# Gate weights of a mixture of experts turned by VectorE and four stores to DRAM instead of by TensorE

### What is the reference?

```
probs = softmax(x @ gate_w.T + gate_b)               # (32, 100, 8)
_, topi = top_k(probs, 2)
onehot = one_hot(topi, 8)
cw = einsum('bske,bsk->bse', onehot, probs[..., :2])  # gate weights
out = 0
for e in range(8):
    h = relu(x @ w1[e] + b1[e])
    h = relu(h @ w2[e] + b2[e])
    h = h @ w3[e] + b3[e]
    out = out + cw[..., e:e + 1] * h
x = layernorm(x + out)
```

### What was edited?

The turn by PE and the copy by DVE go. `cw` becomes a view of a tile of 128 rows (`cwf`) whose rows 96 to 127 are set to zero once. Right behind the last operation of `weighted`, DVE transposes this tile of 128x32 block by block into `cwq`: in each block of 32 partitions now stand the 32 pairs of batch and expert, with 32 tokens along the free axis. SP puts the four blocks together in DRAM by four stores (32 partitions by 32, 32, 32 and 4 numbers), so that `cw_d[g]` is (batch, expert) by token. It waits for all four (64 instead of 16), loads the broadcast into `cwb`, whose layout is now batch, expert, token, and loads `cwT` (8x400) back from DRAM, in a second DMA on the same queue. `scale` reads cwb as 4 runs of 100 numbers with a stride between them. PE's bias product (line 889) waits for that DMA, on one semaphore for each of the two buffers (`cwT_in`), in place of DVE's copy. The logits of the next group wait for the shift before, instead of the copy. DVE's weights wait for the stores of two groups before, instead of PE's turn. The lent bank behind tile 10 stays in use for the turn of the score bound (line 812). The semaphore counts inside the redo block are adapted.

The diff, cut to its core:

```diff
@@ SP
+            def store_weights(g, done):
+                for lo in range(0, T, 32):
+                    n = min(32, T - lo)
+                    sp.dma_start(cw_d[g][:, lo:lo + n], cwq[g % 2][lo:lo + 32, 0:n]).then_inc(done, 16)
             def load_weights(g):
-                return sp.dma_start(cwb[g % 2].rearrange("p e n -> p (e n)"),
-                                    cw_d[g:g + 1].rearrange("o e n -> o (e n)").broadcast_to([128, E * GT]))
+                return sp.dma_start(cwb[g % 2].rearrange("p b e t -> p (b e t)"),
+                                    cw_d[g:g + 1].rearrange("o n t -> o (n t)").broadcast_to([128, E * GT]))
+            def load_turned(g):
+                return sp.dma_start(cwT[g % 2].rearrange("e (b t) -> e b t", b=G),
+                                    cw_d[g].rearrange("(b e) t -> e b t", e=E))
             def spread_weights(g):
-                sp.wait_ge(cwT_ready, g + 1)
-                sp.dma_start(cw_d[g], cwT[g % 2][:, :]).then_inc(cw_out, 16)
-                sp.wait_ge(cw_out, 16 * (g + 1))
+                sp.wait_ge(cw_ready, g + 1)
+                store_weights(g, cw_out)
+                sp.wait_ge(cw_out, 64 * (g + 1))
                 if g >= 2:
                     sp.wait_ge(h2_scaled, E * (g - 1))
                 load_weights(g).then_inc(cwb_in, 16)
+                if g >= 2:
+                    sp.wait_ge(h3_posted, E * (g - 2) + 1)
+                load_turned(g).then_inc(cwT_in[g % 2], 16)
@@ PE
-                    pe.wait_ge(cwT_ready, g)
+                    pe.wait_ge(logits_ready, g)
                 gate_logits(g, bank).then_inc(logits_posted, 1)
-            def weights_first(g, bank=1):
-                pe.wait_ge(cw_ready, g + 1)
-                turn_weights(g, bank).then_inc(cwT_posted, 1)
@@ PE, attention, the lent bank behind tile 10
-                        weights_first(0, e % BANKS)
@@ PE, layer2
-                if i == 0:
-                    pe.wait_ge(cwT_ready, 1)
@@ PE, layer3, first expert of a group
-                    pe.wait_ge(cwT_ready, g + 1)
+                    pe.wait_ge(cwT_in[g % 2], 16 * (g // 2 + 1))
@@ PE, expert loop
-                for n in range(1, NG):
-                    at = i - prepared_at(n)
-                    if at == 8:
-                        weights_first(n)
@@ DVE, weighted
-                return V.tensor_tensor(cw[u][:, :, :], cw[u][:, :, :], oh[:, :, :], ALU.add)
+                link(V.tensor_tensor(cw[u][:, :, :], cw[u][:, :, :], oh[:, :, :], ALU.add))
+                return V.transpose(cwq[u][:, :], cwf[u][:, :])
@@ DVE, gate_weights
-                    dve.wait_ge(cwT_posted, g - 1)
+                    dve.wait_ge(cw_out, 64 * (g - 1))
@@ DVE, before the last attention batch
+            for x in cwf:
+                link3(V.memset(x[96:128, :], 0.0))
@@ DVE, behind it
-            copy_cwT(0, bank)
@@ DVE, scale
-                V.tensor_tensor(h2[i % 3][:, :], h2[i % 3][:, :], cwb[g % 2][:, i % E, :], ALU.mult).then_inc(h2_scaled, 1)
+                h = h2[i % 3].rearrange("p (b t) -> p b t", b=G)
+                V.tensor_tensor(h, h, cwb[g % 2][:, :, i % E, :], ALU.mult).then_inc(h2_scaled, 1)
@@ DVE, expert loop
-                    if i - prepared_at(n) == 9:
-                        copy_cwT(n)
```

More of the change, by code:

```diff
@@ L180, in build @@
         k_d = nc.dram_tensor("k_d", (B, C, S), F32).ap()
-        cw_d = nc.dram_tensor("cw_d", (NG, E, GT), F32).ap()
+        cw_d = nc.dram_tensor("cw_d", (NG, G * E, T), F32).ap()
         ident = sb("ident", [128, 128])
@@ L315, in build @@
         at[0] = stage2
-        x2, fin, pr, cw = ([view(carve(G * k), G * k, rows=T).rearrange("p (b n) -> p b n", b=G) for _ in range(2)]
-                           for k in (C, C, E, E))
+        x2, fin, pr = ([view(carve(G * k), G * k, rows=T).rearrange("p (b n) -> p b n", b=G) for _ in range(2)]
+                       for k in (C, C, E))
+        cwf, cwq = ([view(carve(G * E), G * E) for _ in range(2)] for _ in range(2))
+        cw = [x[0:T, :].rearrange("p (b n) -> p b n", b=G) for x in cwf]
         x2T, h2 = ([view(carve(GT), GT) for _ in range(3)] for _ in range(2))
@@ L323, in build @@
         sm3 = view(carve(128), 128, rows=T)
-        cwb = [view(carve(E * GT), E * GT).rearrange("p (e n) -> p e n", e=E) for _ in range(2)]
+        cwb = [view(carve(E * GT), E * GT).rearrange("p (b e t) -> p b e t", b=G, e=E) for _ in range(2)]
         ps = ctx.enter_context(nc.psum_tensor("ps", [128, 8, 512], F32))
@@ L420, in build @@
         cw_ready = sem("cw_ready")
-        cwT_posted = sem("cwT_posted")
-        cwT_ready = sem("cwT_ready")
+        cwT_in = [sem(f"cwT_in{u}") for u in range(2)]
         again = sem("again")
@@ L563, in _ @@
                                  v_d[bass.ds(b, 1)].rearrange("o p n -> (o p) n")).then_inc(g_in, 16)
-                sp.wait_ge(again, 11)
+                sp.wait_ge(again, 9)
                 sp.wait_ge(cwb_in, 16)
-                sp.dma_start(cw_d[0], cwT[0][:, :]).then_inc(again, 16)
-                sp.wait_ge(again, 27)
+                sp.wait_ge(cwT_in[0], 16)
+                store_weights(0, again)
+                sp.wait_ge(again, 73)
                 load_weights(0).then_inc(again, 16)
+                load_turned(0).then_inc(again, 16)
             spread_weights(1)
@@ L735, in gate_logits @@
                 return last
[L737 to L741, removed]
             def transposed(g, bank=0):
@@ L857, in _ @@
                 gate_logits(0, 1).then_inc(again, 1)
-                pe.wait_ge(again, 9)
-                turn_weights(0, 1).then_inc(again, 1)
-                pe.wait_ge(again, 11)
+                pe.wait_ge(again, 105)
             def layer1(i):
@@ L1135, in _ @@
                 exp_of(0).then_inc(again, 1)
-                act.wait_ge(again, 11)
+                act.wait_ge(again, 9)
             def relu1(i):
@@ L1660, in weighted @@
                 link(last)
-                return V.tensor_tensor(cw[u][:, :, :], cw[u][:, :, :], oh[:, :, :], ALU.add)
-            def weights_out(g, bank):
-                return V.tensor_copy(cwT[g % 2][:, :], ps[0:E, bank, 64:64 + GT])
+                link(V.tensor_tensor(cw[u][:, :, :], cw[u][:, :, :], oh[:, :, :], ALU.add))
+                return V.transpose(cwq[u][:, :], cwf[u][:, :])
             def first_stats(g):
@@ L1690, in gate_weights @@
                 if g >= 2:
-                    dve.wait_ge(cwT_posted, g - 1)
+                    dve.wait_ge(cw_out, 64 * (g - 1))
                 weighted(link3, g).then_inc(cw_ready, 1)
[L1694 to L1698, removed]
-                weights_out(g, bank).then_inc(cwT_ready, 1)
             def attention(b, u, base):
@@ L1805, in _ @@
                 chosen(link, 0)
+                dve.wait_ge(cw_out, 64)
                 weighted(link, 0).then_inc(again, 1)
-                dve.wait_ge(again, 10)
-                weights_out(0, 1).then_inc(again, 1)
-                dve.wait_ge(again, 43)
+                dve.wait_ge(again, 105)
             dve.wait_ge(pv_done, NU * B)
```

### Where does the old version spend its time?

The page is one execution under the profiler, slowest core; times in us unless marked ns, Lnnn a source line. Parts: engine busy times, 40 slices in busy tenths (PEclk is TensorE's granted clock), DMA queues, the critical chain, the costliest instruction groups (busy, mean ns, idle before and its releaser), DMA issues.

```text
span 1148.2 us, 29382 instructions
## 1 busy us (share of the span) xinstructions
PE 1100.3 (96%) x11069; PEld 533.7 (46%) x11069; DVE 530.8 (46%) x1606; ACT 899.1 (78%) x1399; POOL 131.5 (11%) x215
## 2 busy tenths in 40 slices
PE   9699999978999999999999999999999999799997
PEld 5367666653434444444444444444444434455553
DVE  7999999987131131221221311311312223466563
ACT  3577655756898998998989989989989897467674
POOL 1353566632000000000000000000000000000000
PEclk9899999989899999999999999999999999899999
DMA  4389999960221221221311312212212210323230
GB/s 162 135 282 394 409 404 384 347 269 0 74 98 58 82 87 57 85 85 57 106 64 59 111 57 79 91 57 82 87 57 89 80 59 2 113 71 122 74 122 23
DMA packets 33609, 145.57 MB, mean 127 GB/s; under 512 B 4576, under 2 KB 11788, under 8 KB 32396
## 3 DMA queue, kind: packets, MB, share of 16 engines
q1 hardware_dynamic: 33548, 144.83, 35.0%
HBM read 91.11 MB, written 53.71 MB: 126 GB/s over the span
## 4 chain that ended last, share of the span: by engine, by line
PE 73%; POOL 10%; issue 10%; DVE 5%; ACT 2%; POOLq 1%; DMA 0%; SPq 0%; ACTq 0%; DVEq 0%
PE ps L691 31%; PE ps L705 27%; POOL x_all L1210 4%; PE ps L867 3%; POOL arena L1201 3%; POOL x_all L1201 3%; PE ps L876 3%; PE ps L891 3%; PE ps L687 1%; PE ps L585 1%; PE ps L618 1%; PE ps L619 1%; PE ps L646 0%; PE ps L733 0%; ACT L1085 0%
## 5 line engine op out<-in xcount | busy, mean ns | idle before, releaser
L1102 ACT ACTIVATE arena<-ps 128x400 f32<-128x400 f32 (+4 forms) x864 | 610.0, 761 | 70.0 <-PE ps L691 41.5
L691 PE MATMUL ps<-arena 32*128 32x400 f32 (+1 forms) x3072 | 386.6, 547 | 2.1 <-ACT arena L1102 2.1
L705 PE MATMUL ps<-arena 128*18 128x200 f32 x6144 | 337.0, 337 | 0.0
L705 PEld LDWEIGHTS ps<-arena 128*18 128x18 f32 x6144 | 142.2, 97 | 263.2 <-issue 118.8
L1568 DVE COPY arena<-ps 128x400 f32<-128x400 f32 x32 | 18.4, 575 | 376.2 <-PE ps L705 376.2
L691 PEld LDWEIGHTS ps<-arena 32*128 32x128 f32 (+1 forms) x3072 | 127.6, 177 | 133.5 <-ACT arena L1102 101.7
L602 PE MATMUL ps<-wv_s,arena 128*128 128x128 f32 (+1 forms) x768 | 96.4, 278 | 4.0 <-DMA arena<-ctxT_dram 3.8
L602 PEld LDWEIGHTS ps<-wv_s,arena 128*128 128x128 f32 (+1 forms) x768 | 88.0, 186 | 25.0 <-DMA arena<-ctxT_dram 11.8
L607 PE MATMUL ps<-arena,wk_s 128*128 128x482 f32 (+1 forms) x192 | 85.1, 578 | 0.0
L1142 ACT ACTIVATE arena<-ps,arena 128x400 f32<-128x400 f32 x64 | 37.9, 592 | 55.3 <-PE ps L867 55.2
L1584 DVE TENSOR_TENSOR xo<-ps,x_all 100x128 f32 (+1 forms) x32 | 9.3, 291 | 124.6 <-PE ps L687 124.6
(11 more groups left out here) (177 smaller groups left out, 955.2 us busy)
## 6 DMA issues: line engine op xcount, KB each, us to landing
arena<-v_d SPq DMA_DIRECT2D x30, 864.0 KB, 4.4
arena<-ctxT_dram SPq DMA_DIRECT2D x32, 722.0 KB, 8.6
arena<-k_d SPq DMA_DIRECT2D x30, 722.0 KB, 4.1
v_d<-arena SPq DMA_DIRECT2D x22, 864.0 KB, 9.9
k_d<-arena SPq DMA_DIRECT2D x22, 722.0 KB, 11.0
arena<-cw_d SPq DMA_DIRECT2D x8, 1600.0 KB, 6.3
v_d<-x_all SPq DMA_DIRECT2D x10, 864.0 KB, 11.4
k_d<-x_all SPq DMA_DIRECT2D x10, 722.0 KB, 12.4
```

Source lines behind the costliest of these rows:

```text
L691: return nc.tensor.matmul(ps[0:m, bank, 0:4 * T], kT[u][lo:lo + 32, t * 128:t * 128 + m], qbd[u][lo:lo + 32, :, :], start=True, stop=True)
L705: last = nc.tensor.matmul(ps[32 * j:32 * j + 2 * VW, ACC, un * 200:un * 200 + 200], vst[u][0:m, t, c:c + 2 * VW], pexp[t % 3][0:m, o:o + 200],
L1102: nc.scalar.activation(pexp[t % 3][0:m, 4 * T * lo:4 * T * hi].rearrange("p (a n) -> p a n", a=hi - lo), ps[0:m, bank:bank + hi - lo, 0:4 ...
```

### What were the times without the change?

| what | value |
|---|---|
| median of 3 runs | 1149.44 us (1148.58 to 1149.62) |
| profiled execution | 1150.03 us |
| its span, first to last instruction | 1148.2 us |
| PE busy | 1100.3 us, 96% |
| ACT busy | 899.1 us, 78% |
| DVE busy | 530.8 us, 46% |
| chain that ended last | PE 73%, POOL 10%, issue 10%, DVE 5%, ACT 2% |
| idle before L739, all eight groups | 7.7 us, ended by DVE L1661 |

### Did it help?

Run time went down by 0.65%.

| | before | changed |
|---|---|---|
| median | 1149.53 us (1148.58 to 1150.35, 4 runs) | 1141.57 us (1140.87 to 1142.66, 4 runs) |
| ratio | | 0.9935, 95% interval 0.9923 to 0.9947 |
| profiled execution, its span | 1150.03, 1148.2 | 1140.87, 1139.1 |

The changed kernel is 7.96 us faster; forecast were 7.7. In a later comparison of the same two programs it was 6.8 (1149.34 and 1142.54, ratio 0.9943, 0.9929 to 0.9956). Lines of the changed kernel: L869 is layer 1 (L867 before), L876 and L891 are layers 2 and 3, L889 the bias product, L897 the output turns, L1657 and L1658 the last addition of the weights and their transpose, L1812 the scaling (L1824 before), L817 the turn of the score bound (L812 before), L833 PE's branch over the redo block (L829 before), L1564 VectorE's copy of a batch's products (L1568 before).

What follows compares the result with a forecast made beforehand. PE's own sequence was taken to bound the kernel for most of the span. Gains of 4.7 + 0.4 + 0 + 2.6 = 7.7 us took the median from 1149.44 to a forecast 1141.7, range 1139.5 to 1144.8.

Steps and rivals of the forecast that it cites:

- Groups 2 to 7, 0.78 each: Expert loop: removing the gate-weight turn from PE gains 0.78 us a group, 0.44 wait and 0.34 turning; 4.7 in all.
- Group 1, 0.4: Expert loop's group 1, with no output turns at that place: L891 to L867 shortens, gaining 0.4 us.
- Group 0, 0: Turn inside the last attention batch: taken as no gain, bound 0.5 us, since PE then idles until ACT's exps free a bank.
- VectorE's transpose, 0.22, and the scaling unchanged: VectorE in the expert loop: the new 128x32 transpose takes 0.22 us; scaling over 4 runs of 100 numbers stays 0.55.
- SP's queue: Four stores, broadcast and extra load cost nothing: broadcast 1.4 us later at most, load landing 3.8 us before its user.
- The hole, 2.6: Between attention and expert loop: earlier broadcast frees PE's instruction fetch, branch takes 3.6 to 4.0 us, gaining 2.6 (bounds 0, 2.8).
- the clock term: PE at half clock after the hole: a shorter hole could return at most 1.5 us; taken as 0.
- The other engines' fetches, 0: Other engines' fetches now fall under the broadcast: no cost, as ACT's 62 ns branch meant its target was at hand.
- 1: Between attention and expert loop: the hole stays 6.4 us, so only 5.1 us come, 1144.3; chance 0.20.
- 3: Expert loop: turned weights reach L889 late through SP's queue, up to 26 us slower, 1167.6; chance 0.05.
- 4: The turn was covered anyway, so nothing is gained, 1149.4; chance 0.03.
- the second, VectorE's wait in place of the turn: Expert loop: a 1.7 us transpose makes scaling miss its layer 3; only 5.0 us gained, 1144.4; chance 0.07.

Runs made afterwards that it cites:

- the late broadcast: Changed kernel with group 0's gate-weight broadcast and the small load behind it held back until the last attention batch's products were nearly done; 1143.67 us, ratio 0.9950.
- the six named above: Profiles of the changed kernel, its repeat, wait put back, turns put back, and two with prefetch hints; 16.41 to 18.06 us from score bound's turn to first L889.
- the version with the short redo body: Changed kernel with PE's redo block cut to one wait, so its branch jumps over only a few instructions; 1141.83 us, ratio 0.9931.
- the run with 0.08 instead of 4.24 us: Changed kernel with PE's, VectorE's and ScalarE's redo bodies moved in memory so their branches don't jump; 1143.62 us, or 1137.44 with all at program ends.

### Why was the prediction right, point by point?

- *Groups 2 to 7, 0.78 each:* 0.785 measured. The turning, 0.34, is confirmed by itself (0.35). The wait is confirmed as a cost, but not its 0.44: put back alone it cost 0.73. *Group 1, 0.4:* 0.43. *Group 0, 0:* 0.
- *VectorE's transpose, 0.22, and the scaling unchanged:* 0.21 and 0.54.
- *SP's queue:* the first store at 967.01, the broadcast at 969.75, so 2.74 us between them, forecast 2.8. It cost nothing, since L889 waits for no DMA in any group. The Trainium skill (DMA: Bandwidth & Descriptors, Specifications) warns of pieces below 512 B; these of 128 B landed 1.3 us after their issue at best, 1.4 in the median and 2.8 at worst, and the broadcast went out when forecast; no cost of that rule can be told from these times.
- *The hole, 2.6:* the mechanism held and the size did not. The branch went from 6.41 to 4.24 us, above the 3.6 to 4.0 that the prediction named as its sign, and the late broadcast brought 6.18 back. But its value at L889 was 0.8 in the two traces, and 0.5 to 2.2 over the six named above. The step that failed is the clock term taken as 0 with only a gain as its bound: it was a loss of 1.4, as PE worked at 1.2 GHz for 6.1 us instead of 3.3, since the low level began only 0.7 us ahead of its return instead of 3.5. The bounds should have had both signs.
- *The other engines' fetches, 0:* nothing was lost, but the reason given was wrong. A branch record of 62 ns does not say that the target is at hand: VectorE's took 77 ns, and its stall of several us came behind it, as "issue" ahead of the next work; ScalarE's, the one of 62 ns, was followed by the same in the version with the short redo body (4.65 us). VectorE's quotients were ready at 980.1, 1.3 us before PE loaded for them (981.38), so it was covered, and it becomes the bound as soon as PE's fetch is gone.
- *The sum, 7.7 against 7.96 and 6.8:* the traces support 6.3. What the hole gave too little (1.8) was in part made up by 0.36 at the last store, which the prediction did not have. The rest of the 7.96 lies in the stages ahead, which differ by up to 3 us from one profile to another. That the forecast and the first pair of medians agree to 0.3 us is partly luck.
- *The rivals:* 1, 3 and 4 fell to the traces (a branch of 4.24, no wait of L889 for a DMA, 1.11 instead of 1.89). So did the second, VectorE's wait in place of the turn: the scaling ended at 1049.37, 1.5 us before its layer 3 at 1050.92, as forecast.

The Trainium skill (Runtime: NRT & Kernel Launch, Instruction fetch mechanics) says that a taken branch out of the prefetched window stalls on a DMA fetch; the run with 0.08 instead of 4.24 us agrees. The same section holds the fetch of instructions in sequence to be mostly hidden. Here ScalarE's 1.67 and 2.07 us beside packets of its kind's queue speak against relying on that, as far as an order of events can.

### What carries over to other kernels?

Removing an instruction from the bounding engine pays its length; removing its wait pays only if no other wait stands at the same point, so look at who else asks for the same result there. A branch over a cold block, one that usually isn't entered, can cost a DMA: here PE's and VectorE's fetches queued behind a broadcast that had been issued before, and with one of the two gone the other set the price. Such a block can be laid out where the usual path doesn't jump; then every engine's branches have to be read again, since each block moved changes the distance of others. Where a hole ends in a slower clock, forecast its shortening with a clock term of either sign.

### What did the runs show of the hardware that was not expected?

- PE's branch over its redo body took 3.6 to 5.3 us with little or nothing in front of it (0.6 to 1.7 us to its packet, 0.9 to 2.3 for the packet or the longer of two, 1.4 to 1.7 behind it) and 6.2 to 6.4 behind a broadcast of 1.6 MB. The same branch not taken took 0.08.
- VectorE's first branch was followed by work 0.6 us later; with the redo body laid behind the one that it jumps over, by 5.6.
- Prefetch hints on these branches, PE's given 27 us ahead, changed neither the branches nor the packets.
- With the hole at about 4 us, the stretch at 1.2 GHz behind it lasted so differently that the same work took between 7.7 and 9.3 us; with no hole it took 6.7.
- In the two traces compared, the low level at the end of attention lasted 6.8 us each time; with the hole 2.2 us shorter, 2.8 us more of it fell on work.
